# Self-attention: x loaded a second time as 32 by 32 squares and turned by VectorE instead of TensorE and ScalarE

**Profile.** One profiled execution on the slowest core, in us unless ns is written; L12 is line 12 of the kernel. 1 busy time (PEld: TensorE's weight loads), 2 busy tenths in 40 slices (PEclk: granted clock), 3 DMA queues, 4 the chain that ended last, 5 costly groups with the idle time before them and its releaser, 6 DMA issues. The chain is left out here.

```text
span 1193.0 us, 29540 instructions
## 1 busy us (share of the span) xinstructions
PE 1029.4 (86%) x9223; PEld 761.0 (64%) x9223; DVE 839.5 (70%) x2209; ACT 749.9 (63%) x1399; POOL 585.1 (49%) x801
## 2 busy tenths in 40 slices
PE   2699999999999999867777741699999999999965
PEld 1255555555555555544555530699999999999931
DVE  1789899999899999436677775366666666666647
ACT  1688888888888888446566631355555555555526
POOL 1555555555555555002777777244444444444434
PEclk9899999999999999878778765799999999999988
DMA  3101010101010100011112112111111111111157
GB/s 74 36 10 37 10 37 9 35 9 35 9 35 9 35 0 1 1 54 36 64 61 75 42 48 63 43 50 47 47 47 45 47 47 45 47 47 44 39 177 248
DMA packets 70808, 55.09 MB, mean 46 GB/s; under 512 B 11207, under 2 KB 63569, under 8 KB 70753
## 3 DMA queue, kind: packets, MB, share of 16 engines
q1 hardware_dynamic: 50560, 33.13, 9.8%
q0 software_dynamic: 8416, 16.93, 4.3%
q10 hardware_dynamic: 11776, 4.36, 1.3%
HBM read 32.68 MB, written 22.16 MB: 46 GB/s over the span
## 5 line engine op out<-in xcount | busy, mean ns | idle before, releaser
L539 DVE SCALAR_TENSOR_TENSOR near<-ps,c_cw,near 128x512 f32<-128x512 f32 x256 | 177.3, 743 | 29.0 <-ACT near L445 29.0
L1483 DVE TENSOR_TENSOR f_hidden<-ps,f_silu 128x512 f32<-128x512 f32 x135 | 93.4, 692 | 130.9 <-ACT f_silu L1458 113.4
L1390 POOL DMA_INDIRECT results<-f_y,f_place x135 | 134.8, 998 | 33.8 <-POOL f_gate L1388 20.0
L907 POOL DMA_INDIRECT rows<-row,to x128 | 125.4, 980 | 42.4 <-issue 42.4
L305 PE MATMUL ps<-near,qT 128*64 128x512 f32 x512 | 137.7, 616 | 9.6 <-DVE near L547 9.6
L1453 ACT COPY f_w<-w_all 128x512 f32 x135 | 83.6, 619 | 97.2 <-PE ps L1428 96.2
L1414 PE MATMUL ps<-f_xT,f_w 128*128 128x128 f32 x1080 | 144.2, 277 | 0.0
L1419 PE MATMUL ps<-f_xT,f_w 128*128 128x128 f32 x1080 | 143.5, 276 | 0.0
L1428 PE MATMUL ps<-f_w,f_hidden 128*128 128x128 f32 x1080 | 142.7, 275 | 0.0
L199 POOL TENSOR_TENSOR near<-kpad,c_cw 128x1024 f32<-128x1024 f32 x64 | 121.8, 1924 | 35.9 <-ACT kpad L426 35.9
L1414 PEld LDWEIGHTS ps<-f_xT,f_w 128*128 128x128 f32 x1080 | 133.0, 194 | 0.0
(11 more groups left out here) (206 smaller groups left out, 1949.3 us busy)
## 6 DMA issues: line engine op xcount, KB each, us to landing
f_row<-rows SPq DMA_DIRECT2D x135, 65.0 KB, 1.8
c_parts<-results SPq DMA_DIRECT2D x16, 512.0 KB, 5.3
staged<-in_L_ffn_w SPq DMA_DIRECT2D x24, 256.0 KB, 4.1
x_in<-in_x SPq DMA_DIRECT2D x16, 256.0 KB, 2.9
ctx_in<-in_ctx SPq DMA_DIRECT2D x16, 256.0 KB
out<-c_done ACTq DMA_DIRECT2D x16, 256.0 KB, 5.1
results<-f_y,f_place POOLq DMA_INDIRECT x135, 2.3
rows<-row,to POOLq DMA_INDIRECT x128
```

What stands on the lines that cost most here:

```text
L539: nc.vector.scalar_tensor_tensor(out=near[half][:, :, j, :], in0=ps_k, scalar=consts["cw"][:, o, 1:2], in1=near[half][:, :, j, :], op0=ALU ...
L907: pool.indirect_dma_start(rows, bass.IndirectOffsetOnAxis(to[p][:, t, n:n + 1], 0), row[p][:, t, n, :], None).then_inc(scattered[p], 16)
L1390: pool.indirect_dma_start(results, bass.IndirectOffsetOnAxis(place[s][:, 0:1], 0), y[s][:], None, bounds_check=last_place, oob_is_err=Fals ...
L1483: nc.vector.tensor_tensor(hidden[p][:], ps_3[p], silu[p][:], ALU.mult).then_inc(hidden_done, 1)
```

**Old kernel.**

| | before |
|---|---|
| device time, median of 3 runs (lowest to highest) | 1196.05 us (1194.8 to 1196.31) |
| profiled execution: its time / its span | 1194.72 us / 1193.0 us |
| busy in the span: TensorE / VectorE / ScalarE / GpSimd | 1029.4 / 839.5 / 749.9 / 585.1 us |
| transposes of x in the 400 us from 100 to 500 us (L272) | 52 instructions, 8.4 us |
| copies of xT in the same stretch (L409) | 13 instructions, 7.6 us |
| x_in: loads, size, time to landing | 16, 256 KB each, 2.9 us |

**Computes.**

```python
Q = (query @ Wq.T + bq).reshape(b, s, h, dh).transpose(0, 2, 1, 3)
K = (query @ Wk.T + bk).reshape(b, s, h, dh).transpose(0, 2, 1, 3)
V = (query @ Wv.T + bv).reshape(b, s, h, dh).transpose(0, 2, 1, 3)
scores = jnp.einsum('bhqd,bhkd->bhqk', Q, K) / np.sqrt(dh)
x = scores.transpose(0, 2, 1, 3).reshape(b * s, h, s)
x = lax.conv_general_dilated(x, conv_w, window_strides=(1,), padding=[(1, 1)],
                             dimension_numbers=('NCW', 'OIW', 'NCW')) + conv_b[None, :, None]
weights = softmax(x.reshape(b, s, h, s).transpose(0, 2, 1, 3), axis=-1)
out = einsum('bhqk,bhkd->bqhd', weights, V).reshape(b, s, e) @ Wo.T + bo
x = layernorm(query + out)
```

**Modification.** x is loaded a second time, by four transfers per unit, one for each group of 32 features: partition 32j + r of `x_sq` holds, for each block n of 32 tokens, the 32 features of group j of token 32n + r. VectorE's transpose turns each 32x32 square, and its output is `xT` with no further copy. `x_in` is still loaded, for the residual. The transposes of TensorE and the copy of ScalarE go; the turn stands in VectorE's order in the second half-step, between `subtract_top` and the first middle taps.

```diff
--- before.py
+++ after.py
@@ -82,6 +82,9 @@
             return ctx.enter_context(nc.semaphore(name))
 
         x_in = [tile(f"x_in{p}", [P, TG, D]) for p in range(2)]
+
+        SQ = 32
+        x_sq = [tile(f"x_sq{p}", [P, TG * P // SQ, SQ]) for p in range(2)]
         xT = [tile(f"xT{p}", [P, TG * P]) for p in range(2)]
         qT = [tile(f"qT{p}", [P, TG * P]) for p in range(2)]
         kpad = [tile(f"kpad{p}", [P, NB, S + 2]) for p in range(2)]
@@ -120,7 +123,8 @@
 
         x_landed = [sem(f"x_landed{p}") for p in range(2)]
         zeroed, xb_done = sem("zeroed"), sem("xb_done")
-        xT_mm, xT_sb = sem("xT_mm"), sem("xT_sb")
+        xT_sb = sem("xT_sb")
+        sq_landed = [sem(f"sq_landed{p}") for p in range(2)]
         q_mm, q_sb, k_mm, k_sb = sem("q_mm"), sem("q_sb"), sem("k_mm"), sem("k_sb")
         v_mm, v_sb = sem("v_mm"), sem("v_sb")
         near_act, near_pool, near_done = sem("near_act"), sem("near_pool"), sem("near_done")
@@ -141,6 +145,7 @@
         w_turned = [sem(f"w_turned{m}") for m in range(3)]
         w_copied = [sem(f"w_copied{m}") for m in range(3)]
 
+        x_flat = dram["x"].rearrange("b s e -> (b s) e")
         x_tiles = dram["x"].rearrange("(t b) s e -> (b s) t e", b=BT)
         w_tiles = [dram["L0_ffn_w1"].rearrange("e (c f) h -> f e c h", c=4),
                    dram["L0_ffn_w3"].rearrange("e (c f) h -> f e c h", c=4),
@@ -163,7 +168,11 @@
         @block.sync
         def _(sp):
             def load(u, p):
-                need(sp, xT_mm, u - 1)
+                need(sp, xT_sb, u - 1)
+                part = x_flat[bass.ds(TG * P * u, TG * P), :].rearrange("(n r) e -> r n e", r=SQ)
+                for j in range(D // SQ):
+                    sp.dma_start(x_sq[p][SQ * j:SQ * j + SQ, :, :],
+                                 part[:, :, SQ * j:SQ * j + SQ]).then_inc(sq_landed[p], 16)
                 need(sp, xb_done, u - 1)
                 sp.dma_start(x_in[p][:], x_tiles[:, bass.ds(TG * u, TG), :]).then_inc(x_landed[p], 16)
 
@@ -263,17 +272,11 @@
                     last = nc.tensor.transpose(ps_x[:, c * P:(c + 1) * P], staged[m][:, c, :], ident[:])
                 last.then_inc(w_turned[m], 2)
 
-            def x_transposes(u, p):
-                pe.wait_ge(x_landed[p], 8 * (u - p) + 16)
+            def q_products(u, p):
+                pe.wait_ge(xT_sb, u + 1)
                 need(pe, q_sb, u)
                 need(pe, res_done, u - 2)
                 pe.wait_ge(w_copied[1 if p == 0 else 2], u - p + 2)
-                for t in range(TG):
-                    last = nc.tensor.transpose(ps_x[:, t * P:(t + 1) * P], x_in[p][:, t, :], ident[:])
-                last.then_inc(xT_mm, 1)
-
-            def q_products(u, p):
-                pe.wait_ge(xT_sb, u + 1)
                 nc.tensor.matmul(ps_x, consts["wqT"][:], xT[p][:], start=True, stop=True).then_inc(q_mm, 1)
 
             def k_products(u, p):
@@ -375,8 +378,6 @@
                 score(1)
                 if h == 0 and y is not None:
                     heads_transposes(y, u, p)
-                if h == 1 and u is not None:
-                    x_transposes(u, p)
                 turn(2)
                 output(0)
                 score(2)
@@ -401,12 +402,6 @@
         @block.scalar
         def _(act):
             act.wait_ge(zeroed, 4)
-
-            def copy_xT(u, p):
-                act.wait_ge(xT_mm, u + 1)
-                need(act, v_mm, 2 * u - 2)
-                need(act, k_mm, u - 1)
-                nc.scalar.copy(xT[p][:], ps_x).then_inc(xT_sb, 1)
 
             def copy_q(u, p):
                 act.wait_ge(q_mm, u + 1)
@@ -496,8 +491,6 @@
                     near_taps(k[0], 1 - p, h, k[2], 2)
                 if h == 0 and y is not None:
                     copy_oT(y)
-                if h == 1 and u is not None:
-                    copy_xT(u, p)
                 if z is not None:
                     copy_pT(z[2], 2)
                 if k is not None:
@@ -530,6 +523,12 @@
                 last.then_inc(zeroed, 1)
             dve.wait_ge(zeroed, 4)
 
+            def turn_x(u, p):
+                dve.wait_ge(sq_landed[p], 32 * (u - p) + 64)
+                need(dve, v_mm, 2 * u - 2)
+                need(dve, k_mm, u - 1)
+                nc.vector.transpose(xT[p][:], x_sq[p][:].rearrange("p n c -> p (n c)")).then_inc(xT_sb, 1)
+
             def middle_taps(half, n, j):
                 if j < 4:
                     dve.wait_ge(near_act, 4 * n + j + 1)
@@ -591,7 +590,7 @@
                 last.then_inc(mv_done, 1)
 
             def step(i, p, h):
-                y = stage(i, 3, UNITS)
+                u, y = stage(i, 0, UNITS), stage(i, 3, UNITS)
                 k, w, z = item(i, h, 2), item(i, h, 3), item(i, h, 4)
 
                 def middle(*heads_of):
@@ -601,6 +600,8 @@
 
                 if z is not None:
                     subtract_top(z[2], 1)
+                if h == 1 and u is not None:
+                    turn_x(u, p)
                 middle(0, 1, 4, 5)
                 if w is not None:
                     row_top(w[2], 0)
```

**Forecast.** The prediction took the loop through TensorE and VectorE as the bound, with VectorE's circle setting the unit after the change: 1196 + 3.5 (units) + 1.5 (start) = 1201 us, range 1192 to 1209.

**After the run.** The edit hardly moved the run time (+0.46%).

The changed kernel takes 1201.43 us (median of 5 runs, 1200.27 to 1202.83) against 1195.77 us for the kernel before (5 runs). The ratio is 1.0046, with a 95% interval of 1.0033 to 1.0058: slower by about half a per cent. The profiled execution took 1200.27 us, its span is 1198.5 us.

A forecast was written before the change was run, and what follows sets the result against it.

The forecast's parts named there:

- TensorE looks like the limit, but the loop closes through both: Between 200 and 300 us TensorE is busy 98.7 of 100, VectorE 91.1; VectorE's part has about 0.4 us of slack.
- The turn at 0.65 us, the loss at 0.25 us a unit: VectorE's turn before the last taps: 28.89 - 0.41 + 0.65 = 29.13 us a unit, 3.5 us over some 14 units.
- TensorE's saving becomes a wait ahead of the key product: Removing four transposes saves TensorE at most 0.63 us a unit, which it then spends waiting before the key product.
- The start at 1.5 us: Eight loads of 128-byte pieces go ahead of the first expert weights in the same queue; 1.5 us allowed.
- The sum: Whole kernel: 1196 + 3.5 + 1.5 = 1201 us.
- The other side, "the turn fills VectorE's waits": Turn fits VectorE's slack or waits; TensorE alone sets 14 units, about 0.5 us saved each, about 1189 us; faster 0.18.

**Why the prediction was right.**

It said 1201 us and slower; it was 1201.43, ratio 1.0046 (1.0033 to 1.0058). The main cause: the turn on VectorE stands in the stretch that runs without a wait into the last taps, for which the next key product on TensorE must wait, and it is longer than the slack there. A unit of 512 tokens grew from 28.62 to 28.86 us. With that turn alone added to the old kernel, and nothing else changed, the units were 28.86 us too and the kernel took 1200.25 us, 3.9 more than the kernel before timed beside it (1196.32). The second cause is the start: the 32 by 32 squares of the first two units were issued ahead of the first weights. With only that order reversed the kernel took 1199.02 us, and the 3.6 us by which the fourth unit was late were gone.

- **"TensorE looks like the limit, but the loop closes through both."** Right, and decisive. TensorE was busy 98.7 us of 100 and VectorE 91.1, so a rule by busy share would have moved work from TensorE to VectorE and expected a gain. The shares don't show that VectorE's waits lay elsewhere (1.1 us a unit for ScalarE's taps) and that only about 0.4 us lay between its last taps and TensorE's key product. That gap went from 0.43 to 0.06 us.
- **The turn at 0.65 us, the loss at 0.25 us a unit.** Measured 0.70 us, 0.63 to VectorE's next start, and 0.24 a unit. That is 0.63 less the 0.37 us of the gap ahead of the key product that were used up. The prediction took its slack from another place, the 0.41 us that VectorE waits ahead of the row maximum (`row_top`). That slack was not what was used up: VectorE still waits there, 0.27 us, and the row maximum starts 7.1 us after the key product in both kernels. The two figures were alike, so the sum held, which is luck. The Trainium skill says in "Vector Engine (DVE) Microarchitecture Reference", section "The reshape front-end and per-opcode configuration", that the turn of 32 by 32 squares is pipelined to one element per cycle per lane. No run here measures the cycle, but the trace fits: the turn takes 0.70 us, as long as a tap of the same 512 elements (1.41 for two).
- **"TensorE's saving becomes a wait ahead of the key product."** Right for most of it: 13 new waits in 400 us, 5.3 us in all, 0.4 a unit. In every second unit another 0.41 us became a wait for ScalarE's copy `probsT` where the transposes had stood (six times, 2.4 us). The four transposes had cost TensorE 0.47 us a unit, from their start to that of the next instruction (302.26 and 302.73); in the trace a transpose is one instruction, not two: 52 in 13 units of four tiles.
- **The start at 1.5 us.** Mis-sized: 3.6 us by the fourth unit, 2.3 of them by the first key product. The prediction blamed the queue of 128-byte pieces; the trace shows the issue instead. Eight more transfers cost SyncE about 0.5 us each, the weights were issued 4.0 us later and landed as fast as before once issued (3.8 us against 3.7). The Trainium skill says in "DMA: Bandwidth & Descriptors", section "Issuing engines are not separate DMA queues", that the sequencer's time to initiate a transfer is usually small beside the transfer. Here one issue took 0.5 us beside 2.0 from a square's issue to its landing, and eight of them took as long as the weights from issue to use. Another 1.2 us went between the second and the third key product, where TensorE ran its scores at the lower level of its clock (granted clock 0.50, 1.98 us instead of 1.08). With the squares behind the weights the granted clock of that stretch was 1.00 and those 1.2 us were not lost; why the clock fell stays open, since TensorE's wait of 2.4 us just ahead of it was the same in both kernels.
- **The sum.** Predicted 3.5 us in the units and 1.5 at the start, 5.0 in all. The last key product was 2.9 + 3.6 = 6.5 us late, the measured time 5.7; the profiled execution made up 1.0 us behind it, where the code is unchanged (this remainder varied from 739.2 to 741.9 us over the five kernels). So the total is nearer than its terms were, and that it came within 0.5 us is luck.
- **The other side, "the turn fills VectorE's waits".** It was a matter of one line. With the turn moved a half-step ahead, into the wait for ScalarE, the units took 28.43 us and the kernel 1195.70, as much as before the change (ratio 0.9997, 0.9988 to 1.0007). The units gained 0.19 us on the kernel before, not the 0.47 of the transposes: in every second unit TensorE waited 0.41 us for a copy of ScalarE instead, and in the others the key product again followed VectorE's last taps at once. So TensorE alone did not set the unit there either, and ScalarE, which the prediction called not the limit, had a part in it. The late start took up the rest of the gain.

**What to carry to other kernels.**

Moving work from the busiest engine to one with 9% of idle time gains only if the idle time is where the work is put. Follow the loop through the waits: find the instruction on the other engine that waits for the stretch, and compare the price of the new instruction with that gap, not with the engine's idle share; if the gap is too small, look for the place where the engine waits for somebody else. Splitting a load into several transfers costs issue time on the engine that sends them, so put them behind whatever the start of the pipeline is waiting for.

**What the runs showed of the hardware that was not expected.**

- A transfer issued by SyncE took it about 0.5 us, whether it moved 64 KB in 128-byte pieces (1.94 us for four) or 256 KB in larger ones (0.94 us for two before the change), so four small loads cost four times the issue of one large one.
- The second load added 33,792 packets on that queue (84,352 instead of 50,560) and raised the share of the 16 engines from 9.8% to 12.1%, and yet a unit with VectorE's turn took 28.86 us with it and 28.86 us without it. A cost hidden behind VectorE would not show in this pair.
- VectorE's turn of a 128x512 float32 tile cost the same 0.70 us on real data and on a constant tile.
